# A transformer layer with self and cross attention: mask product over two chunks in one instruction, second transposition at the end of slot 2, output row ahead of the mask in slot 1

## The chip, the cores and the metric

The kernel runs on one core of one Trainium2 chip. A core has five engines that run their own instruction streams and meet only at semaphores: TensorE (PE in the profile; PEld is its loading of weights), VectorE (DVE), ScalarE (ACT), GpSimd (POOL) and SyncE (SP), which here issues the DMAs. The metric is the device time of one launch in microseconds (us); less is better.

## The reference, cut to what matters

```python
def layernorm(x, scale, bias):
    m = jnp.mean(x, axis=-1, keepdims=True)
    v = jnp.mean(jnp.square(x - m), axis=-1, keepdims=True)
    return (x - m) * jax.lax.rsqrt(v + EPS) * scale + bias
def attention(q, k, v, mask):                       # 16 heads of 32
    scores = jnp.einsum('bhqd,bhkd->bhqk', q, k) / jnp.sqrt(jnp.float32(HD))
    scores = scores * mask - 10000.0 * (1.0 - mask)
    probs = jax.nn.softmax(scores, axis=-1)
    return jnp.einsum('bhqk,bhkd->bhqd', probs, v)
...                                                 # x, ctx: (32, 128, 512)
qkv = layernorm(x, ln1_s, ln1_b) @ w_qkv + b_qkv    # self attention
x = x + merge_heads(attention(q, k, v, mask_self)) @ w_ao + b_ao
q = layernorm(x, ln2_s, ln2_b) @ w_q + b_q          # cross attention
k, v = split(ctx @ w_kv + b_kv)
x = x + merge_heads(attention(q, k, v, mask_cross)) @ w_co + b_co
h = layernorm(x, ln3_s, ln3_b)                      # MLP of width 2048
return x + gelu(h @ w1 + b1) @ w2 + b2
```

## The kernel before

The 32 sequences are taken two at a time: groups 0 to 15 are self attention, groups 16 to 31 cross attention, then an MLP stage takes four sequences at a time. Every matmul operand is split into a high and a low fp16 part, and a product is three passes (`PASSES`), so that TensorE has much to do. Because fp16 has a narrow range, the largest magnitudes of weights, inputs and norm rows are looked up (`look_self`, `look`, `scale_norm`) and turned into powers of two.

A group of the attention stages is eight **slots**, written out by hand for each engine in a function `slot(g, n, cur, prev, nxt)`. Slot n of group g does chunk n of the group (sequence n // 4, four heads out of 16), and beside it pieces of the groups next to it. `run` (L326) calls the slots in order, in part in hardware loops. What stands in a slot:

- PE: in slots 4 to 7 keys and queries of group g+1 (`keys`, `queries`, the tiles `a_ps_c` and `a_ps_q`, line L572), in slots 1 and 2 the values (`values`, L584), in slots 0 and 3 the output projection of group g-1 (`outputs`, L584), in slots 3 and 7 the scores (`scores`, L542, `a_ps_s`), in every slot the transposition of the probabilities of two slots ago (`transpose_probs`, L551), in slots 2 and 6 the product of probabilities and values (L563), and the transposition of the next group's normalised input (`flip_x`, L647), once for each of its two sequences. `flips` (L291) says in which slot these two stand, and whether before or behind the rest of the slot (`last`).
- DVE: in every slot the product of the scores with the mask, in place in PSUM (`scale_scores`, L870, 128 partitions by 4 heads by 128), the sum with the additive mask and the row maximum (`mask_scores`, L880), the reciprocal of the sums of two slots ago (`invert_sums`, L889), in slots 1 and 4 an output row of group g-1 (`output_row`, L897, `a_y_t`), the low parts of what was transposed (`low_flip`, L904 and L906), a look at or a split of a piece of weights (L1093, L1101), and the statistics and the centring of group g+2.
- ACT: exponentials with their sums (L758), copies out of PSUM (L749 probabilities, L772 keys and queries, L781 values) and the high parts of what was transposed (L788, L790).
- POOL: the probabilities times the reciprocal (`normalise`, L1253), which the transposition waits for, and half of the layer norm.

The chain on which much turns is in slot 4. `scores(g, 1)` ends slot 3 on PE. DVE's slot 4 waits for them, takes the mask product of chunk 4, and then `output_row(g - 1, 1)`, which reads `a_ps_q`. PE's `queries(g + 1, 0)` in slot 4 writes `a_ps_q` anew, and waits for that row:

```python
elif known(g, 2):
    pe.wait_ge(s["y_done"], at((g - 1) * GB))
```

In the same way `flip_x(g, 1)` waits until DVE has the low part of sequence 0 (`xTl_done`), since both go through `a_ps_c`. In groups 14 and 30, slot 3, DVE also scales the norm rows of the next stage (`input_scales`, with `scale_norm` in it).

At the start SP loads the two input tiles, the norm rows, then the weights of the keys (`load_raw(sp, WK, c)`, four of 256 KB), then the rest. DVE scales the norm rows, centres and normalises group 0, and then takes the largest magnitude of the weights of the keys (L1045).

## Time and profile before

| | us |
|---|---|
| median of 3 runs | 1778.62 (1777.15 to 1781.05) |
| the profiled execution | 1779.09 |
| its span, first to last instruction | 1777.3 |

| engine | busy, us | share of the span |
|---|---|---|
| PE | 1689.2 | 95% |
| ACT | 1036.9 | 58% |
| DVE | 1033.2 | 58% |
| POOL | 658.8 | 37% |

The attention stages take the span's first 1090 us or so and the MLP the rest. In the page's 40 slices PE is busy nine tenths or more everywhere but in the first one, which has three, the second, which has eight, and one around the change of stages, which has seven. A busy share of nine tenths still hides short waits between matmuls, so the rows below are mostly rows of time lines, in which an operation's start, its length and the idle time ahead of it can be read.

### The profile page before, as it was taken

What the parts mean: (1) busy time and instruction counts of PE and PEld (TensorE: products, weight loads), DVE (VectorE), ACT (ScalarE), POOL (GpSimd) and SP (SyncE); (2) the same over time, 40 slices, a digit from 0 to 9 for tenths busy, and PEclk for the clock granted to TensorE, in tenths of its full rate; (3) what the DMA queues carried; (4) which work ended last, traced back from release to release, by engine and by line L of the source; (5) the groups of instructions that cost most, each with busy time, mean ns of one, the idle gap of its engine ahead of it and who ended that gap; (6) DMA issues with size and microseconds to landing.
All of it is one profiled execution on the core that took longest, in us unless ns stands there. A gap on an engine that the chain in (4) does not pass through costs nothing. (4 is left out here: it accounts for less than half of the span.)

```text
span 1777.3 us, 40192 instructions
## 1 busy us (share of the span) xinstructions
PE 1689.2 (95%) x13342; PEld 1032.7 (58%) x13342; DVE 1033.2 (58%) x3584; ACT 1036.9 (58%) x3138; POOL 658.8 (37%) x812
## 2 busy tenths in 40 slices
PE   3899999999999999999999997999999999999999
PEld 2567676766766766767667663444444444444444
DVE  6877777777776677777777764623233332324221
ACT  3677777778877777777788865532323232323332
POOL 0456556565654554655555642202020201010110
PEclk9999999999999999999999999999999999999999
DMA  5332223222231232332222312310101020202010
GB/s 157 98 103 92 89 86 100 86 64 88 92 102 52 82 111 92 112 100 97 91 94 99 116 40 94 96 60 13 59 12 65 6 66 5 71 0 71 0 48 24
DMA packets 83236, 130.31 MB, mean 73 GB/s; under 512 B 14144, under 2 KB 22336, under 8 KB 83136
## 3 DMA queue, kind: packets, MB, share of 16 engines
q1 hardware_dynamic: 83136, 129.04, 22.6%
q8 instruction: 55, 0.90, 0.2%
q14 instruction: 45, 0.37, 0.1%
HBM read 103.83 MB, written 25.17 MB: 73 GB/s over the span
## 5 line engine op out<-in xcount | busy, mean ns | idle before, releaser
L1253 POOL TENSOR_TENSOR a_p_s<-a_p_s,a_rcp 128x512 f32<-128x512 f32 x256 | 266.6, 1041 | 444.5 <-DVE a_rcp L889 444.4
L758 ACT ACTIVATE a_p_s<-a_t_s,a_mx 128x128 f32<-128x128 f32 x1024 | 398.7, 396 | 10.0 <-DVE a_mx L880 10.0
L1437 PE MATMUL m_ps_y<-w,m_g_r 128*128 128x512 f16 x1536 | 353.2, 379 | 0.0
L1423 PE MATMUL m_ps_h<-mlp_xT,w 128*128 128x512 f16 x1536 | 349.8, 379 | 2.0 <-PEq L407 1.7
L1522 DVE SCALAR_TENSOR_TENSOR m_g_r<-m_g_t,up_by,m_g_r 128x512 f16<-128x512 f32 x128 | 103.3, 807 | 407.0 <-ACT m_g_r L1495 406.6
L1423 PEld LDWEIGHTS m_ps_h<-mlp_xT,w 128*128 128x128 f16 x1536 | 150.0, 98 | 182.3 <-issue 2.2
L1437 PEld LDWEIGHTS m_ps_y<-w,m_g_r 128*128 128x128 f16 x1536 | 150.2, 98 | 176.6 <-DVE m_g_r L1522 0.2
L880 DVE CUSTOM_DVE_ANT_0 a_t_s<-a_ps_s,a_m_add 128x128 f32<-128x128 f32 x1024 | 231.3, 282 | 6.2 <-DVE a_ps_s L870 6.1
L1478 ACT ACTIVATE m_g_t<-m_ps_h,bias_cols,back 128x512 f32<-128x512 f32 x128 | 99.4, 776 | 222.6 <-PE m_ps_h L1423 222.6
L870 DVE TENSOR_TENSOR a_ps_s<-a_ps_s,a_m_mul 128x512 f32<-128x512 f32 x256 | 176.2, 688 | 52.3 <-PE a_ps_s L542 51.9
L749 ACT COPY a_pT<-a_ps_t 128x512 f32<-128x512 f32 x256 | 149.0, 582 | 93.9 <-PE a_ps_t L551 93.8
L1495 ACT ACTIVATE m_g_r<-m_g_t,up_by 128x512 f16<-128x512 f32 x128 | 92.4, 722 | 188.1 <-PE m_ps_y L1437 186.3
L572 PE MATMUL a_ps_q<-a_xT,w 128*128 128x256 f16 x1536 | 191.1, 275 | 9.2 <-DVE a_y_t L897 6.1
L758 ACT ACTIVATION_READ_ACCUMULATOR a_p_s<-a_t_s,a_mx 128x1 f32 x1024 | 197.6, 193 | 0.0
L584 PE MATMUL a_ps_q<-w,a_cT 128*128 128x512 f16 x768 | 185.0, 381 | 5.7 <-ACT a_v_t L781 4.2
L1591 POOL TENSOR_TENSOR m_rstd<-m_mv,eps_t 128x1 f32<-128x1 f32 x28 | 5.4, 191 | 491.0 <-DVE m_mv L1539 491.0
L572 PEld LDWEIGHTS a_ps_q<-a_xT,w 128*128 128x128 f16 x1536 | 146.2, 98 | 40.7 <-DVE a_y_t L897 17.2
L551 PE MATMUL a_ps_t<-ident,a_p_s 128*128 128x128 f32 x1024 | 157.8, 277 | 11.8 <-POOL a_p_s L1253 11.8
L551 PEld LDWEIGHTS a_ps_t<-ident,a_p_s 128*128 128x128 f32 x1024 | 122.2, 142 | 48.4 <-POOL a_p_s L1253 27.5
L584 PEld LDWEIGHTS a_ps_q<-w,a_cT 128*128 128x128 f16 x768 | 71.1, 98 | 79.8 <-issue 4.9
L772 ACT ACTIVATE qk<-a_ps_q,bias_cols,back 128x256 f32<-128x256 f32 x128 | 72.2, 564 | 59.1 <-PE a_ps_q L572 58.1
L572 PE MATMUL a_ps_c<-a_xT,w 128*128 128x256 f16 x768 | 95.7, 275 | 6.7 <-DVE w L1191 4.8
(118 smaller groups left out, 2264.5 us busy)
## 6 DMA issues: line engine op xcount, KB each, us to landing
w_stage<-in_w SPq DMA_DIRECT2D x64, 256.0 KB, 3.3
a_x_t<-in_x SPq DMA_DIRECT2D x32, 256.0 KB, 2.6
a_res_t<-in_x SPq DMA_DIRECT2D x32, 256.0 KB, 3.1
x_after_self<-a_y_t SPq DMA_DIRECT2D x32, 256.0 KB, 2.0
w_stage<-in_ctx SPq DMA_DIRECT2D x32, 256.0 KB, 3.1
a_x_t<-x_after_self SPq DMA_DIRECT2D x32, 256.0 KB, 2.7
a_enc_t<-in_ctx SPq DMA_DIRECT2D x32, 256.0 KB, 3.5
a_res_t<-x_after_self SPq DMA_DIRECT2D x32, 256.0 KB, 2.9
```

Source lines behind the costliest of these rows:

```text
L551: last = nc.tensor.transpose(ps_t[:, j], p_s[:, n % 2, j], ident[:])
L572: last = nc.tensor.matmul((ps_c if unit == WK else ps_q)[:, 0:GB], weights(g, hw)[:, unit, kc, c * P:(c + 1) * P], xt[:, hx, kc], start=(k ...
L584: last = nc.tensor.matmul(bank, lhs(hx, kc), weights(g, hw)[:, unit, kc], start=(k == 0), stop=(k == 2 * n - 1))
L749: nc.scalar.copy(pT[:, n % KC], ps_t[:]).then_inc(s["pT_copied"], 1)
L758: last = nc.scalar.activation(p_s[:, n % 2, j], t_s[:, n % 2, j], ACT.Exp, scale=-1.0, bias=mx[:, n % 2, j:j + 1], accum_out=sums[:, n % 2 ...
L870: nc.vector.tensor_tensor(ps_s[:, :, c], ps_s[:, :, c], m_mul[:, b].unsqueeze(1).to_broadcast([P, HQ, P]), ALU.mult).then_inc(s["scaled"], 1)
L880: last = nc.vector.tensor_tensor_reduce(out=t_s[:, n % 2, j], in0=ps_s[:, j, c], in1=m_add[:, b], scale=-1.0, scalar=LEAST, op0=ALU.add, o ...
L1253: nc.gpsimd.tensor_tensor(p_s[:, n % 2], p_s[:, n % 2], rcp[:, n % 2].unsqueeze(2).to_broadcast([P, HQ, P]), ALU.mult).then_inc(s["normal" ...
L1423: last = nc.tensor.matmul(ps_h[j % 2][:], w1[hw][:, j // KC, kc, (j % KC) * P:(j % KC + 1) * P], xT[:, hx, kc], start=(k == 0), stop=(k == ...
L1437: last = nc.tensor.matmul(ps_y[b][:], g_r[:, j % 2, hg, b * P:(b + 1) * P], w2[hw][:, j // KC, j % KC], start=(j == 0 and x == 0), stop=(j ...
L1478: nc.scalar.activation(g_t[:, j % 2], ps_h[j % 2][:], ACT.Gelu_apprx_tanh, bias=bias_cols[:, UP, j:j + 1], scale=back[:, UP, 0:1]).then_in ...
L1522: nc.vector.scalar_tensor_tensor(out=g_r[:, j % 2, LO], in0=g_t[:, j % 2], scalar=up_by[:, SG:SG + 1], in1=g_r[:, j % 2, HI], op0=ALU.mult ...
```

## The change

Six edits, all in the attention stages:

1. `scale_scores` takes two chunks in one instruction (128 by 4 by 256), and is called in slots 0, 2, 4 and 6 only.
2. In self attention the second `flip_x` moves from slot 3, where it split the output projection in two, to the end of slot 2.
3. In slot 1 reciprocal and output row stand ahead of the mask, with no wait for the mask product between them.
4. In groups 14 and 30 `scale_norm` stays in slot 3, and the rest of `input_scales` moves to slot 5.
5. At the start SP loads the weights of the keys ahead of the norm rows.
6. At the start DVE looks at the weights of the keys before it scales the norm rows.

```diff
@@ flips @@
                 if not crosses(g + 1):
-                    return [("x", g + 1, n - 2)] if not last and n in (2, 3) else []
+                    return [("x", g + 1, int(last))] if n == 2 else []
@@ sync @@
-                    load_norm(sp, SELF)
                     for c in range(KC):
                         load_raw(sp, WK, c)
+                    load_norm(sp, SELF)
@@ vector: scale_scores @@
-                        nc.vector.tensor_tensor(ps_s[:, :, c], ps_s[:, :, c],
-                                                m_mul[:, b].unsqueeze(1).to_broadcast([P, HQ, P]),
-                                                ALU.mult).then_inc(s["scaled"], 1)
+                        nc.vector.tensor_tensor(ps_s[:, :, c:c + 2], ps_s[:, :, c:c + 2],
+                                                m_mul[:, b].unsqueeze(1).unsqueeze(1).to_broadcast([P, HQ, 2, P]),
+                                                ALU.mult).then_inc(s["scaled"], 2)
@@ vector: slot @@
-                        if cur:
+                        if n == 1 and prev:
+                            invert_sums(*lag(g, n, 2))
+                            output_row(g - 1, 0)
+                        if cur and n % 2 == 0:
                             scale_scores(g, n)
-                        if n == 1 and prev:
-                            if cur:
-                                dve.wait_ge(s["scaled"], at(slot_no(g, n)))
-                            invert_sums(*lag(g, n, 2))
-                        if n in (1, 4) and prev:
-                            output_row(g - 1, n // 4)
-
-                        if n % KC == 0 and cur and known(g, 1):
+                        if n == 4 and prev:
+                            output_row(g - 1, 1)
+
+                        if n % KC < 2 and cur and known(g, 1):
                             dve.wait_ge(s["scaled"], at(slot_no(g, n)))
                             dve.sem_inc(s["mask_begun"], 1)
-                        if n % KC and (cur if n >= 2 else prev and n != 1):
-                            if cur:
+                        if n % KC and (cur if n >= 2 else False):
+                            if cur and (n % KC > 1 or not known(g, 1)):
                                 dve.wait_ge(s["scaled"], at(slot_no(g, n)))
                             invert_sums(*lag(g, n, 2))
@@ vector: scales and start @@
                     def input_scales(st):
-                        scale_norm(st)
...
                         if (g, n) in ((NG - 2, 3), (gN - 2, 3)):
+                            scale_norm(CROSS if g < NG else UP)
+                        if (g, n) in ((NG - 2, 5), (gN - 2, 5)):
                             input_scales(CROSS if g < NG else UP)
...
+                    look_self((WK,), 0)
                     scale_norm(SELF)
...
-                    look_self((WK,), 0)
```

What this does to the order of instructions on an engine is seen in three places.

PE in the loop over self-attention groups, from the end of slot 2 to the start of slot 4; L647 is the second `flip_x`, L584 with `a_cT` the output projection. Before:

```order
L551 MATMUL a_ps_t<-ident,a_p_s 128x128 x4
...
L584 MATMUL a_ps_q<-w_0,a_cT 128x512 x6
...
L647 MATMUL a_ps_c<-ident,a_xn 128x128 x4
L584 MATMUL a_ps_q<-w_0,a_cT 128x512 x6
...
L551 MATMUL a_ps_t<-ident,a_p_s 128x128 x4
...
L542 MATMUL a_ps_s<-qk 128x128 x16
```

and in the changed kernel:

```order
L551 MATMUL a_ps_t<-ident,a_p_s 128x128 x4
...
L647 MATMUL a_ps_c<-ident,a_xn 128x128 x4
...
L584 MATMUL a_ps_q<-w_0,a_cT 128x512 x12
...
L551 MATMUL a_ps_t<-ident,a_p_s 128x128 x4
...
L542 MATMUL a_ps_s<-qk 128x128 x16
```

The second transposition now stands ahead of the whole output projection.

DVE in the same loop, from slot 2 to the output row of slot 4 (the rows of the mask are left out); L904 is the low part of a transposed input, L870 the mask product. Before:

```order
L904 TENSOR_TENSOR a_xT<-a_ps_c,a_xT 128x4x128
L870 TENSOR_TENSOR a_ps_s<-a_ps_s,a_m_mul 128x4x128
...
L889 RECIPROCAL a_rcp<-a_sums 128x4
...
L904 TENSOR_TENSOR a_xT<-a_ps_c,a_xT 128x4x128
L1093 TENSOR_REDUCE fresh<-w_stage 128x1
...
L889 RECIPROCAL a_rcp<-a_sums 128x4
...
L870 TENSOR_TENSOR a_ps_s<-a_ps_s,a_m_mul 128x4x128
L897 SCALAR_TENSOR_TENSOR a_y_t<-a_ps_q,back,a_res_t 128x512
```

and in the changed kernel, whose lines are one further on from here:

```order
L905 TENSOR_TENSOR a_xT<-a_ps_c,a_xT 128x4x128
...
L905 TENSOR_TENSOR a_xT<-a_ps_c,a_xT 128x4x128
...
L890 RECIPROCAL a_rcp<-a_sums 128x4
...
L1093 TENSOR_REDUCE fresh<-w_stage 128x1
...
L890 RECIPROCAL a_rcp<-a_sums 128x4
...
L871 TENSOR_TENSOR a_ps_s<-a_ps_s,a_m_mul 128x4x256
L898 SCALAR_TENSOR_TENSOR a_y_t<-a_ps_q,back,a_res_t 128x512
```

The product of slot 3 is gone, both low parts stand ahead of the reciprocal, and the product ahead of the output row is twice as wide.

DVE in group 0, slots 2 and 3, in the changed kernel: the second low part (L905) stands between a look at weights and the statistics, and the reciprocal of slot 3 behind both. Before, the second low part stood behind that reciprocal.

```order
L905 TENSOR_TENSOR a_xT<-a_ps_c,a_xT 128x4x128
L1089 TENSOR_REDUCE peaks<-w_stage 128x1
L905 TENSOR_TENSOR a_xT<-a_ps_c,a_xT 128x4x128
L923 BN_STATS a_stat<-a_x_t 128x6 x2
L890 RECIPROCAL a_rcp<-a_sums 128x4
```

## Rows read from the trace of the kernel before

**Rows 1.** The page, part 1: busy time, share of the span, instructions.
```profile
PE 1689.2 (95%) x13342; PEld 1032.7 (58%) x13342; DVE 1033.2 (58%) x3584; ACT 1036.9 (58%) x3138; POOL 658.8 (37%) x812
```

**Rows 2.** Time line of PE, group 6, slots 3 and 4: start, length, operation, [idle before].
```profile
249.16 1.47 PE L584 MATMUL a_ps_q<-w,a_cT 128*128 128x512 f16 x6 [0.24 <-ACT a_v_t L781]
...
253.83 1.49 PE L572 MATMUL a_ps_c<-a_xT,w 128*128 128x256 f16 x12
255.46 1.48 PE L572 MATMUL a_ps_q<-a_xT,w 128*128 128x256 f16 x12
```

**Rows 3.** Time line of DVE, the same slots.
```profile
251.72 0.69 DVE L904 TENSOR_TENSOR a_xT<-a_ps_c,a_xT 128x512 f16<-128x512 f32 x1 [1.42 <-ACT a_xT L788]
...
254.05 0.70 DVE L870 TENSOR_TENSOR a_ps_s<-a_ps_s,a_m_mul 128x512 f32<-128x512 f32 x1 [0.76 <-PE a_ps_s L542]
254.66 0.74 DVE L897 SCALAR_TENSOR_TENSOR a_y_t<-a_ps_q,back,a_res_t 128x512 f32<-128x512 f32 x1
```

**Rows 4.** Groups of DVE by shape: shapes, count, busy us, mean ns, idle before.
```profile
L870 DVE TENSOR_TENSOR a_ps_s<-a_ps_s,a_m_mul 128x512 f32<-128x512 f32 x256 | 176.2, 688 | 52.3 <-PE a_ps_s L542 51.9 <-DVE back L1081 0.2 <-DVE up_by L1028 0.2
...
L1035 DVE TENSOR_REDUCE part<-norm_row 128x2 f32<-128x1024 f32 x3 | 3.6, 1214 | 4.1 <-DMA norm_row<-in_ln_b 4.1
...
L1039 DVE TENSOR_SCALAR norm_row<-norm_row,up_by 128x1024 f32<-128x1024 f32 x3 | 2.3, 753 | 0.1
```

**Rows 5.** Waits of the whole span: total us, times, longest us.
```profile
PEld a_ps_q L572 <- DVE a_y_t L897: 17.2, 29, 3.5
...
PE a_ps_s L542 <- ACT qk L772: 7.4, 17, 1.1
```

**Rows 6.** Time line of PE, a cross-attention group, end of slot 3.
```profile
767.52 1.46 PE L584 MATMUL a_ps_q<-w,a_cT 128*128 128x512 f16 x6
768.96 0.66 PE L551 MATMUL a_ps_t<-ident,a_p_s 128*128 128x128 f32 x4
```

**Rows 7.** Time line of POOL, the same slot.
```profile
767.87 1.04 POOL L1253 TENSOR_TENSOR a_p_s<-a_p_s,a_rcp 128x512 f32<-128x512 f32 x1 [3.11 <-DVE a_rcp L889]
```

**Rows 8.** Time line of PE, slot 4 of groups 14 and 30.
```profile
509.03 1.48 PE L572 MATMUL a_ps_q<-a_xT,w 128*128 128x256 f16 x12 [2.88 <-DVE a_y_t L897]
...
1034.59 2.74 PE L572 MATMUL a_ps_q<-a_xT,w 128*128 128x256 f16 x12 [3.25 <-DVE a_y_t L897]
...
1040.53 1.47 PE L572 MATMUL a_ps_q<-a_xT,w 128*128 128x256 f16 x12
```

**Rows 9.** Windows: busy us of PE, PEld, DVE, ACT, POOL; PEclk; DMA share; GB/s.
```profile
1036.00:1038.00 2.00, 2.00 (x12) 1.63 (x10) 1.97 (x12) 0.56 (x1) 1.06 (x2) 0.50 0.46 132
```

**Rows 10.** Time line of DVE, group 30, end of slot 3 and start of slot 4.
```profile
1031.54 0.15 DVE L1149 TENSOR_TENSOR big<-power 128x1 f32<-128x1 f32 x1
...
1033.08 0.18 DVE L889 RECIPROCAL a_rcp<-a_sums 128x4 f32<-128x4 f32 x1 [0.23 <-DVE back L1157]
```

**Rows 11.** Time line of SP's DMA queue at the start.
```profile
2.59 3.37 SPq L202 DMA_DIRECT2D raw_wt<-in_w_qkv  x4
```

**Rows 12.** DMA issues of the first 6 us: count, size, us to landing.
```profile
norm_row<-in_ln_b SPq DMA_DIRECT2D x1, 256.0 KB, 7.2
```

**Rows 13.** Time line of DVE at the start.
```profile
9.32 1.22 DVE L1035 TENSOR_REDUCE part<-norm_row 128x2 f32<-128x1024 f32 x1 [4.08 <-DMA norm_row<-in_ln_b]
...
15.07 2.28 DVE L1045 TENSOR_REDUCE most_self<-raw_wt 128x1 f32<-128x2048 f32 x1
17.82 0.69 DVE L904 TENSOR_TENSOR a_xT<-a_ps_c,a_xT 128x512 f16<-128x512 f32 x1 [0.47 <-ACT a_xT L788]
```

**Rows 14.** Time line of PE, group 0, slots 2 and 3.
```profile
63.06 1.06 PE L647 MATMUL a_ps_c<-ident,a_xn 128*128 128x128 f32 x4
65.71 0.66 PE L551 MATMUL a_ps_t<-ident,a_p_s 128*128 128x128 f32 x4 [1.59 <-POOL a_p_s L1253]
```

**Rows 15.** Time line of DVE, the same slots.
```profile
62.45 1.27 DVE L922 BATCH_NORM_STATS2 a_stat<-a_x_t 128x6 f32<-128x512 f32 x2
...
64.36 0.18 DVE L889 RECIPROCAL a_rcp<-a_sums 128x4 f32<-128x4 f32 x1
```

## The prediction

> **What bounds the kernel now.** I read the page first: PE is busy for 95% of the span and every other engine for at most 58% [rows 1]. So the time is PE's work and the gaps in it. The change takes nothing from PE's work, it moves gaps. The gaps are found in PE's time line and in the view of waits, and for each the reader should ask which engine ends it last. Three kinds matter. In slot 4 the queries start 255.46, and the output row on DVE, which empties their bank, runs from 254.66 for 0.74, so to 255.40 [rows 2, 3]: PE waits for this row. The view of waits has 29 such waits of the weight load [rows 5], nearly one for each of the 30 groups, 1 to 30, that have this row and queries of a next group behind it. In slot 3 of self attention PE waits 0.24 for the copy of the values [rows 2]. At the end of slot 7 it waits for ACT's copy of the queries, 17 times, 7.4 us in all [rows 5].
>
> **Part 1, the mask product of two chunks.** In slot 4 DVE idles until the scores are there, takes the product at 254.05, and starts the output row 0.61 later [rows 3]. Nothing covers this: scores, product, row, queries are one chain, DVE idle ahead of it (0.76) and PE waiting at its end. In the changed kernel the product between them is twice as wide, so each group's queries come later by what 512 more elements cost. No row of before shows that product at 1024 elements. The bounds: a fp32 instruction over 128x1024 takes 753 ns as a product with a scalar in SBUF and 1214 as a reduction, and two of the present products would take 1376; the present one takes 688 [rows 4]. So +0.07 to +0.69. The reduction runs at the pace of the present product (512 more elements than 688 for 526 ns), the scaling at about twice it, and ours is a product of two tensors, like the 688. I take the reduction's pace: 1214 - 688 = 0.53. Over 30 groups: **+15.9**.
>
> The Trainium skill (VectorE: DVE Perf Modes, The perf-mode tier table) says that a product of two fp32 tensors, or one with an operand in PSUM, runs at one element a cycle only, while fp32 copies and scalings within SBUF reach two. By that rule the 753 is no model for this product; by the 753 the term would be some +2 instead. What it saves, one fixed cost for every two products, falls on DVE, which is busy 58%, and counts only where DVE is late.
>
> **Part 2, the second transposition at the end of slot 2.** It fills the time in which PE waits 0.24 for the values, and the output projection then runs in one piece. But DVE's reciprocal of slot 3 now stands behind the low part of this transposition, and the normalised probabilities for PE's transposition in slot 3 come just about when PE asks for them. I take -0.22 of the possible -0.24 (bounds 0 and -0.24) in groups 1 to 10: **-2.2**. In groups 11 to 14 a split of weights keeps DVE late in slot 2, the moved transposition waits for the first low part, and the rest of the slot with it: +0.25 each, **+1.0** (0 to +2). The idle 1.42 of DVE ahead of the low part [rows 3] moves with it and costs nothing.
>
> **Part 3, slot 3 without a product.** In cross attention the flips stay, but the reciprocal in slot 3 no longer stands behind a product. PE starts its transposition 1.44 after a projection of six whose twelve otherwise take 2.60, so 1.30 for six, right when POOL is done, 767.87 + 1.04 = 768.91 [rows 6, 7]. These 0.14 go in 14 groups: **-2.0** (0 to -2.2). Slot 1 has the output row earlier, but nobody waits there for it: the next user of the bank comes in slot 2. It is worth 0.6 once, in the first cross group, and some 0.5 where attention runs out and DVE is late; with 0.3 in group 1: **-1.4** (0 to -3), small terms, estimated from waits for POOL like the one of rows 14.
>
> **Part 4, groups 14 and 30.** In group 30 the small steps between 1031.54 and 1033.08 leave the chain to the output row [rows 10]: -1.54, against +0.53 that is counted already. The pause of 3.25 then gets near 2.3. After the pause of 3.25 the granted clock was 0.50, that is 1.2 instead of 2.4 GHz [rows 9], twelve matmuls took 2.74 instead of 1.47, and from 1034.59 to 1040.53 [rows 8] half of the time was lost to this: 2.9. After the pause of 2.88 in group 14 the twelve took 1.48 [rows 8], so the clock had held. A pause of 2.3 should hold it too. So -1.5 - 2.9 = **-4.4** (-1.0 if it falls anyway). In group 14 only one small step leaves the chain, some **-0.4**.
>
> **Parts 5 and 6, the start.** Before, the norm rows land at 9.32, 7.2 after their issue [rows 12, 13], and everything follows from there: scaling, centring, transposing. The look at the weights of the keys, 2.28 at 15.07, ran while DVE had to wait for ACT anyway, until 17.82 (0.47 were left) [rows 13]. So bringing it forward gains nothing. But four loads with 3.37 of issue time [rows 11] go ahead of the norm rows, which are then issued at 5.5 instead of 2.1. With the same 7.2 they land at 12.8: **+3.5**. The bounds: if the later issue is made up in part, they land at 10.7, and the look is over by about 11, +1.4 to +1.7; if they wait for all bytes ahead of them, +4.5. Nothing on DVE behind this has slack until the first scores.
>
> The Trainium skill (DMA: Bandwidth & Descriptors, Two DMAs through the same engine are not ordered) says that within one queue of a DMA engine descriptors start in order. By that the norm rows come behind the whole megabyte of weights; without it the delay would be near its lower bound.
>
> **Group 0.** Here the moved low part does harm. PE's second transposition runs 63.06 to 64.1 [rows 14], ACT needs some 0.6 for the high part and DVE as much for the low one (0.69 with its end [rows 3]), and only behind that stand the statistics, 1.27 [rows 15], and the reciprocal: at 66.5 instead of 64.36 [rows 15], **+2.1**. PE's pause of 1.59 [rows 14] becomes 3.7, longer than the 3.25 after which the clock fell, so I add what a fallen clock cost there, less a little since PE was slow here already: +2.5, and take off 0.3 for a wait in slot 7. **+4.3** (+1.5 to +5).
>
> **The sum.** 15.9 - 2.2 + 1.0 - 2.0 - 1.4 - 4.4 - 0.4 + 3.5 + 4.3 = **+14.3**. The profiled execution took 1779.09 (span 1777.3), so 1793.4; it lies 0.5 above the median of the runs, so the prediction is **1793**. The MLP keeps its work and its length.
>
> **Rivals.** (a) *The wide product is cheap.* If it costs near 753, part 1 is 30 x 0.07 = 2.1 instead of 15.9, and the sum is +0.5; with start and group 0 at their lower bounds (-4.9 together) it is -4.4: 1774, **faster**. The place is slot 4, the price is the width's, and it decides below about 0.2 a group. Against it speaks the 1214 of the reduction, for it only the 753 [rows 4]. (b) *ACT takes it up.* At the end of slot 7 PE waits 0.40 for ACT in many groups, 7.4 in all [rows 5]. If ACT doesn't move with PE, later queries eat this wait and a group loses 0.13: 30 x 0.13 = 4, sum +2.4, 1781, within the noise. Against it: ACT itself waits for PE's queries in slots 4 and 6, so the wait should come along. (c) *The start and group 0 are milder:* both at their lower bounds, +9.4, 1788. (d) *The clock falls in group 14 too.* Its pause of 2.88 grows by the wider product and by part 2, less the small step: some 3.3, about the 3.25 after which the clock fell. Then 2.9 more, 1796, and 1799 if group 30's falls too. That the change does nothing is out: the rows of its order show the product with 256 columns for each head.
>
> **How the numbers follow.** The forecast (1790 to 1795) has 0.43, (d) 0.17, (c) 0.18, (b) 0.12, (a) 0.10. The likeliest is 1793. From 1781 to 1798 it holds (b), (c), the forecast and most of (d), some 0.85; (a) is left out. A measurement of this kernel can tell about 0.2% from no change, 3.6 us. Faster: (a), 0.10. Same: (b), 0.12. Slower: the rest, 0.78.
>
> **What would show it.** The wide product at about 1.2 us; in slot 4 the output row 1.14 behind the product's start instead of 0.61, and PE's queries 0.06 behind its end; groups of self attention longer by 0.3 and of cross attention by 0.4; no wait for the values in slot 3; the norm rows landing near 13; in group 0 a pause near 3.7; in group 30 twelve queries in 1.48. It is wrong if the product takes under 1 us, if group lengths stay, or if the norm rows land before 10.

## The result, and the profile after

The changed kernel takes 1792.47 us in the median of 4 runs (1789.62 to 1794.14), the kernel before 1777.88 beside it (1776.42 to 1781.05). The ratio is 1.0071, 95% interval 1.0055 to 1.0086: slower by 0.7%, some 12.6 us by the ratio and 14.6 by the medians. The profiled execution took 1791.9 with a span of 1790.1, against a span of 1777.3 before. Four of the executions behind this document's tables, one of the kernel before and one each of three experiments, were slow ones at a lower clock (2211 to 2937 us), which the ratios leave out and which move no median by more than 0.7. The page of the changed kernel, part 1, answers [rows 1]:

```profile
PE 1685.9 (94%) x13342; PEld 1033.8 (58%) x13342; DVE 1008.7 (56%) x3456; ACT 1037.1 (58%) x3138; POOL 658.5 (37%) x812
```

DVE has 128 instructions and 24.5 us less, PE has as many instructions as before, and the time is longer. Less work on an engine at 58% did not shorten the whole.

**Slot 4.** The group of DVE's products by shape (shapes, count, busy us, mean ns) answers [rows 4]:

```profile
L871 DVE TENSOR_TENSOR a_ps_s<-a_ps_s,a_m_mul 128x1024 f32<-128x1024 f32 x128 | 156.6, 1223 | 76.9 <-PE a_ps_s L542 60.6 <-issue 15.4 <-DVE back L1081 0.2
```

One product takes 1223 ns, 535 more than the 688 before, close to the reduction's 526. (The Trainium skill, VectorE: DVE Perf Modes, The perf-mode tier table, has such a product at its slowest tier, 2293 ns for 2048 elements. That is 1070 more than our 1223 for 1024, twice the 535 for 512, so the trace agrees.) In the time lines of group 6, PE and then DVE, it delays the queries, as [rows 2, 3] and the first fence below, from the kernel before, show by comparison:

```profile
252.72 1.17 PE L542 MATMUL a_ps_s<-qk 32*128 32x128 f32 x32
```

The changed kernel, PE:

```profile
259.12 1.17 PE L542 MATMUL a_ps_s<-qk 32*128 32x128 f32 x32
...
262.46 1.48 PE L572 MATMUL a_ps_q<-a_xT,w 128*128 128x256 f16 x12 [0.75 <-DVE a_y_t L898]
```

The changed kernel, DVE:

```profile
260.52 1.23 DVE L871 TENSOR_TENSOR a_ps_s<-a_ps_s,a_m_mul 128x1024 f32<-128x1024 f32 x1 [1.45 <-PE a_ps_s L542]
261.66 0.74 DVE L898 SCALAR_TENSOR_TENSOR a_y_t<-a_ps_q,back,a_res_t 128x512 f32<-128x512 f32 x1
```

From the start of the scores, the product came at +1.33 before and at +1.40 after, the row at +1.94 and +2.54, the queries at +2.74 and +3.34. So a group loses 0.60: 0.53 by the width, and 0.07 because the wide product starts a little later behind the same scores. In the view of waits, PE and its weight load now wait 30 times for this row, and the sums answer [rows 5]:

```profile
PEld a_ps_q L572 <- DVE a_y_t L898: 33.6, 30, 3.4
...
PE a_ps_q L572 <- DVE a_y_t L898: 25.2, 30, 3.1
```

**Where the 12.8 of the spans lie.** The starts of the scores (L542) in PE's time line cut the program into half groups. Slots 4 to 7 are the stretch from the scores of sequence 1 to the next scores, slots 0 to 3 the other. The table has the mean length of a half in us, in the kernel before, the changed one, and five of the experiments below.

| stretch | before | changed | wide product alone | transposition alone | both | row first, on changed | row first, on before |
|---|---|---|---|---|---|---|---|
| first scores at | 46.74 | 47.91 | 45.72 | 46.88 | 45.28 | 47.86 | 45.86 |
| group 0, whole | 34.63 | 37.70 | 34.20 | 39.87 | 38.04 | 38.06 | 34.94 |
| groups 1-10, slots 0-3 | 15.78 | 15.65 | 15.78 | 16.39 | 15.65 | 15.65 | 15.78 |
| groups 1-10, slots 4-7 | 15.42 | 15.97 | 15.95 | 15.42 | 15.96 | 15.10 | 15.10 |
| groups 11-14, slots 0-3 | 15.84 | 15.62 | 15.84 | 16.50 | 15.64 | 15.63 | 15.87 |
| groups 17-29, slots 0-3 | 17.02 | 16.79 | 16.79 | 17.02 | 16.79 | 16.79 | 17.02 |
| groups 17-29, slots 4-7 | 15.37 | 16.00 | 16.00 | 15.37 | 16.01 | 15.26 | 15.17 |
| group 14, slots 4-7 | 18.42 | 20.33 | 20.65 | 17.81 | 20.78 | 18.92 | 19.51 |
| group 30, slots 4-7 | 21.19 | 17.41 | 20.69 | 18.31 | 20.47 | 17.27 | 17.81 |

**Start.** DVE's time line, and then SP's queue, answer [rows 11, 13]; the last row (count, size, us to landing) answers [rows 12]:

```profile
8.21 2.29 DVE L1045 TENSOR_REDUCE most_self<-raw_wt 128x1 f32<-128x2048 f32 x1 [3.32 <-DMA raw_wt<-in_w_qkv]
10.53 1.22 DVE L1035 TENSOR_REDUCE part<-norm_row 128x2 f32<-128x1024 f32 x1
```

```profile
1.65 1.85 SPq L202 DMA_DIRECT2D raw_wt<-in_w_qkv  x4
...
4.01 0.43 SPq L218 DMA_DIRECT2D norm_row<-in_ln_b  x1
```

```profile
norm_row<-in_ln_b SPq DMA_DIRECT2D x1, 256.0 KB, 5.5
```

The four loads took 1.85 to issue instead of 3.37, and the norm rows landed 5.5 behind their issue instead of 7.2, at 9.5. They had landed when the look was done (the second DVE row has no wait). So between these two traces the first scores come 1.2 later, and what the reduction waited for is the end of the look.

The other traces of this record show that the pair is not a typical one. Eight executions have the loads and the look as before: there the reduction over the norm rows starts at 7.88 to 9.46 (median 8.47), and the first scores come at 45.28 to 46.88 (median 46.01), so the trace of the kernel before, with 9.32 and 46.74, is a late one. Five have parts 5 and 6: 9.96 to 10.58 (median 10.05), and 47.43 to 48.32 (median 47.91). By the medians the start is 1.9 later.

**Group 0**, slot 3, answers [rows 14, 15]: DVE, PE, and the window behind (columns as in [rows 9], so the granted clock is the third number from the end).

```profile
66.80 0.16 DVE L890 RECIPROCAL a_rcp<-a_sums 128x4 f32<-128x4 f32 x1
```

```profile
68.14 1.12 PE L551 MATMUL a_ps_t<-ident,a_p_s 128*128 128x128 f32 x4 [3.79 <-POOL a_p_s L1254]
```

```profile
68.00:70.00 2.00, 1.86 (x19) 1.54 (x22) 0.59 (x4) 0.71 (x2) 1.33 (x4) 0.50 0.24 52
```

The pause is 3.79 instead of 1.59 and the granted clock behind it is 0.50 (from 65.7 to 72.5), which is 1.2 instead of 2.4 GHz. In the kernel before it was low in this group too, for a shorter time and earlier, ahead of the pause (from 60.9 to 64.3):

```profile
62.00:64.00 2.00, 2.00 (x9) 1.52 (x8) 2.00 (x4) 1.28 (x3) 0.00 (x0) 0.50 0.20 32
```

So only a part of the longer pause is DVE's. Counted from the first scores, the reciprocal comes at 18.89 instead of 17.62, and PE's transposition at 20.22 instead of 18.97: 1.3 later. The rest of the 2.20 is that PE, at the full clock, was done earlier with what stands ahead of the pause.

**Groups 14 and 30**, slot 4, PE, with the window behind group 14's pause; they answer [rows 8, 9]:

```profile
518.65 1.81 PE L572 MATMUL a_ps_q<-a_xT,w 128*128 128x256 f16 x12 [3.12 <-DVE a_y_t L898]
...
1049.83 1.49 PE L572 MATMUL a_ps_q<-a_xT,w 128*128 128x256 f16 x12 [2.34 <-DVE a_y_t L898]
```

```profile
520.00:522.00 2.00, 2.00 (x12) 1.65 (x10) 1.00 (x10) 1.21 (x3) 1.74 (x2) 0.50 0.49 139
```

The clock fell in group 14, where it had held before (as the prediction's rival (d) has it), and held in group 30, where it had fallen.

**Cross attention**, end of slot 3, POOL and PE, answers [rows 6, 7]: POOL is done at 846.45, and PE starts 1.29 behind the projection of 845.80 instead of 1.44.

```profile
845.41 1.04 POOL L1254 TENSOR_TENSOR a_p_s<-a_p_s,a_rcp 128x512 f32<-128x512 f32 x1 [2.88 <-DVE a_rcp L890]
```

```profile
845.80 1.46 PE L584 MATMUL a_ps_q<-w,a_cT 128*128 128x512 f16 x6
847.09 0.60 PE L551 MATMUL a_ps_t<-ident,a_p_s 128*128 128x128 f32 x4
```

### The profile page after: what moved, and what is told of

Read it like the earlier page. It is cut to its first block and busy times, and to the rows that moved or that the text cites. A ratio compares the mean times of both kernels' runs of the same rounds, so it can differ in the third digit from the quotient of the medians.

```text
span 1790.1 us, 40223 instructions
## 1 busy us (share of the span) xinstructions
PE 1685.9 (94%) x13342; PEld 1033.8 (58%) x13342; DVE 1008.7 (56%) x3456; ACT 1037.1 (58%) x3138; POOL 658.5 (37%) x812
## 5 line engine op out<-in xcount | busy, mean ns | idle before, releaser
L871 DVE TENSOR_TENSOR a_ps_s<-a_ps_s,a_m_mul 128x1024 f32<-128x1024 f32 x128 | 156.6, 1223 | 76.9 <-PE a_ps_s L542 60.6
L584 PE MATMUL a_ps_q<-w,a_cT 128*128 128x512 f16 x768 | 182.7, 381 | 1.8 <-DVE a_cT L907 1.4
L584 PEld LDWEIGHTS a_ps_q<-w,a_cT 128*128 128x128 f16 x768 | 71.9, 98 | 76.5 <-DVE a_cT L907 1.7
```

The source lines that it names most:

```text
L584: last = nc.tensor.matmul(bank, lhs(hx, kc), weights(g, hw)[:, unit, kc], start=(k == 0), stop=(k == 2 * n - 1))
L871: nc.vector.tensor_tensor(ps_s[:, :, c:c + 2], ps_s[:, :, c:c + 2], m_mul[:, b].unsqueeze(1).unsqueeze(1).to_broadcast([P, HQ, 2, P]), ALU ...
```

## The experiments

The kernel before ran beside each set of kernels, on the same chip; its medians were 1780.41, 1779.54, 1778.90 and 1779.10. A gain or loss in us is the ratio's, times 1779. All rows but two are clear of zero; parts 5 and 6, and part 5 alone, are not.

| kernel | median, us | ratio to before (95%) | us |
|---|---|---|---|
| before + wide product (part 1) | 1792.65 | 1.0075 (1.0061 to 1.0088) | +13.3 |
| before + transposition (part 2) | 1791.39 | 1.0066 (1.0052 to 1.0080) | +11.8 |
| before + both | 1795.66 | 1.0092 (1.0076 to 1.0107) | +16.4 |
| changed, narrow product | 1789.15 | 1.0053 (1.0040 to 1.0067) | +9.4 |
| before + start (parts 5, 6) | 1779.91 | 1.0008 (0.9999 to 1.0017) | +1.4 |
| before + loads (part 5) | 1779.57 | 1.0002 (0.9993 to 1.0011) | +0.3 |
| before + scales (part 4) | 1775.83 | 0.9980 (0.9970 to 0.9989) | -3.6 |
| changed, old group 0 | 1790.31 | 1.0061 (1.0047 to 1.0075) | +10.9 |
| changed, row first | 1769.57 | 0.9945 (0.9932 to 0.9959) | -9.8 |
| before, row first | 1770.41 | 0.9959 (0.9945 to 0.9972) | -7.3 |
| all together | 1764.04 | 0.9915 (0.9899 to 0.9930) | -15.1 |

**The wide product alone.**

```diff
-                        nc.vector.tensor_tensor(ps_s[:, :, c], ps_s[:, :, c],
+                        nc.vector.tensor_tensor(ps_s[:, :, c:c + 2], ps_s[:, :, c:c + 2],
...
-                        if cur:
+                        if cur and n % 2 == 0:
                             scale_scores(g, n)
```

> The kernel before, with the mask product of two chunks (part 1) alone. Theory (the chain scores, product, output row, queries in slot 4 carries the whole cost): in every group the queries of slot 4 start 0.6 later, as in the traces of before and after (idle ahead of the queries 0.92 instead of 0.32), so 30 x 0.6 = +18; in group 14 the pause goes from 2.88 to about 3.4 and the granted clock may fall, up to +2 more: 1796 to 1798. Rival (the cost comes from the moved transpositions, the start and the clock, and the fixed cost saved on DVE pays for the wide product): less than +8, so under 1786.

It measured +13.3 (1792.65, where 1796 to 1798 was expected). In the view of waits, PE's wait for the row is that of the changed kernel:

```profile
PE a_ps_q L572 <- DVE a_y_t L897: 27.1, 30, 4.0
```

The cost in slots 4 to 7 is there in full (15.95 against 15.42, 16.00 against 15.37). It is under the expected 18 because slots 0 to 3 of cross attention give back 0.23 each and group 16 1.2, which the expectation had left out. The rival, under +8, is out.

**The narrow product in the changed kernel.**

```diff
-                        nc.vector.tensor_tensor(ps_s[:, :, c:c + 2], ps_s[:, :, c:c + 2],
+                        nc.vector.tensor_tensor(ps_s[:, :, c], ps_s[:, :, c],
...
-                        if cur and n % 2 == 0:
+                        if cur:
                             scale_scores(g, n)
```

> The changed kernel with the mask product of one chunk in every slot again, all other parts kept (part 1 undone). Theory (chain in slot 4): the idle time ahead of the queries of slot 4 falls from 0.92 to 0.32 or so, 30 x 0.6 = -18 against the changed kernel, and group 14 keeps its clock (-1.5): 1773 to 1775, a little faster than before. Rival (the other parts carry the cost): still 1785 or more.

This expectation failed: 1789.15, not 1774, and by the time alone the rival (1785 or more) would stand. The queries' wait went as foretold (they start 2.74 behind the scores again, and slots 4 to 7 of groups 1 to 10 take 15.45), but another came:

```profile
PE a_ps_t L551 <- POOL a_p_s L1254: 25.2, 31, 4.5
```

Before, PE waited 11.8 us for POOL there, and in the changed kernel 8.8. Slots 0 to 3 of groups 1 to 10 take 16.38 in this run, against 15.65 in the changed kernel. So the parts are not independent, and the next run says which of them does this.

**The transposition alone.**

```diff
-                    return [("x", g + 1, n - 2)] if not last and n in (2, 3) else []
+                    return [("x", g + 1, int(last))] if n == 2 else []
```

> The kernel before, with the second transposition at the end of slot 2 (part 2) alone. Theory from the two traces: groups 1 to 10 gain no more than 0.1 each (-1), since DVE still has the product and now the low part ahead of the reciprocal of slot 3, and group 0 loses 1.7 to 3: +1 to +3, 1779 to 1781. Rival (the prediction's own term): -0.22 in each of groups 1 to 10, so -2.2, +1.0 in groups 11 to 14 and +4.3 in group 0: +3 with group lengths of self attention down by 0.2.

Both accounts failed: +11.8. Slots 0 to 3 of groups 1 to 10 take 16.39, as in the run before. One group's slots 2 and 3, DVE, then POOL, then PE, show why:

```profile
226.74 0.69 DVE L904 TENSOR_TENSOR a_xT<-a_ps_c,a_xT 128x512 f16<-128x512 f32 x1 [1.43 <-ACT a_xT L788]
227.35 0.69 DVE L870 TENSOR_TENSOR a_ps_s<-a_ps_s,a_m_mul 128x512 f32<-128x512 f32 x1
228.07 0.18 DVE L889 RECIPROCAL a_rcp<-a_sums 128x4 f32<-128x4 f32 x1
```

```profile
228.33 1.04 POOL L1253 TENSOR_TENSOR a_p_s<-a_p_s,a_rcp 128x512 f32<-128x512 f32 x1 [3.70 <-DVE a_rcp L889]
```

```profile
229.42 0.66 PE L551 MATMUL a_ps_t<-ident,a_p_s 128*128 128x128 f32 x4 [0.75 <-POOL a_p_s L1253]
```

DVE waits 1.43 for ACT before the second low part. What stands behind it in DVE's order is late from there on: the product, the reciprocal, POOL's multiplication, PE's transposition. PE waits 0.75. Counted from a group's first scores (group 6), the reciprocal comes at 14.47 instead of 12.34 and PE's transposition at 15.82 instead of 15.23; the half group is 0.61 longer in the mean of groups 1 to 10 (16.39 against 15.78). The 1.42 of idle DVE in [rows 3], which the prediction let move at no cost, costs here.

**Both.** This run says whether that account holds: the wide product takes slot 3's product out of the way.

```diff
-                    return [("x", g + 1, n - 2)] if not last and n in (2, 3) else []
+                    return [("x", g + 1, int(last))] if n == 2 else []
...
-                        nc.vector.tensor_tensor(ps_s[:, :, c], ps_s[:, :, c],
+                        nc.vector.tensor_tensor(ps_s[:, :, c:c + 2], ps_s[:, :, c:c + 2],
...
-                        if cur:
+                        if cur and n % 2 == 0:
```

> The kernel before with parts 1 and 2 alone (product of two chunks, second transposition at the end of slot 2). If the parts added up as they measured alone (+13.3 and +11.8 here), +25: 1805. Theory (part 2 costs 0.61 in slots 0 to 3 of each self group only while the product stands ahead of the reciprocal in slot 3; part 1 takes the product out of slot 3): +13 from part 1, -0.13 in each of groups 1 to 14, and 3 to 4 for group 0, so about +15: 1794 to 1796.

It measured +16.4 (1795.66), as this account has it, where the two alone sum to +25.1. DVE and PE in one group:

```profile
254.20 0.69 DVE L904 TENSOR_TENSOR a_xT<-a_ps_c,a_xT 128x512 f16<-128x512 f32 x1 [1.43 <-ACT a_xT L788]
254.81 0.17 DVE L889 RECIPROCAL a_rcp<-a_sums 128x4 f32<-128x4 f32 x1
```

```profile
253.38 2.75 PE L584 MATMUL a_ps_q<-w,a_cT 128*128 128x512 f16 x12
256.15 0.66 PE L551 MATMUL a_ps_t<-ident,a_p_s 128*128 128x128 f32 x4
```

The reciprocal is 0.61 behind the low part instead of 1.33, PE has no recorded wait, and slots 0 to 3 are at 15.65. The saving over the sum by halves is 10 x 0.74 + 4 x 0.86 = 10.8, and group 0 gives 1.4 more; the times, with their scatter, show 8.7.

This run says one thing more. It lacks parts 3 to 6, and yet all its half groups are within 0.1 of the changed kernel's, but for groups 0, 14 and 30. So outside those groups part 3 brought nothing that can be seen: what slots 0 to 3 of cross attention and of group 16 gain is there with the wide product alone.

**The start, in two steps.** The run of parts 5 and 6 has both edits below, the run of part 5 alone only the loads:

```diff
-                    load_norm(sp, SELF)
                     for c in range(KC):
                         load_raw(sp, WK, c)
+                    load_norm(sp, SELF)
...
+                    look_self((WK,), 0)
                     scale_norm(SELF)
...
-                    look_self((WK,), 0)
```

> The kernel before, with the changed start alone (parts 5 and 6: weights of the keys loaded ahead of the norm rows and looked at first). Theory from the trace of after: the look ends at 10.5, the norm rows are there by then, the first scores come 1.2 later: +1.2, 1779. Rival (the prediction's term): norm rows land 3.5 later, +3.5, 1781.4.

> The kernel before with the changed order of the loads alone (weights of the keys ahead of the norm rows, part 5); the look at these weights stays behind the normalisation. In the changed kernel the norm rows were there by the end of the look at 10.53 at the latest, so when they landed is hidden by the look. Theory (the loads cost little by themselves, the position of the look sets the start): the norm rows land between 9.3 and 10.3, the reduction over them starts by then, the first scores come 0 to 1.0 later than in the kernel before. Rival (the prediction's term: landing follows the later issue, 7.2 behind it): the norm rows are issued at 4.0 and land at 11.2, so this run starts later than the one with the look moved too, by +1.9 against before. Time: 1779 to 1780 or 1781; the trace tells more than the times here.

DVE's time line, with parts 5 and 6 and then with part 5 alone:

```profile
7.72 2.29 DVE L1045 TENSOR_REDUCE most_self<-raw_wt 128x1 f32<-128x2048 f32 x1 [2.75 <-DMA raw_wt<-in_w_qkv]
10.04 1.22 DVE L1035 TENSOR_REDUCE part<-norm_row 128x2 f32<-128x1024 f32 x1
```

```profile
9.56 1.22 DVE L1035 TENSOR_REDUCE part<-norm_row 128x2 f32<-128x1024 f32 x1 [4.56 <-DMA norm_row<-in_ln_b]
```

The times (+0.3, with -1.2 to +2.0, and +1.4, with -0.2 to +3.0) can't be told from zero, but they shut out the prediction's +3.5. In all five traces with parts 5 and 6 the reduction starts when the look ends, and the norm rows had landed by then (4.9 to 5.5 behind an issue at 4.01), so there the look sets the start.

What the order of the loads costs by itself isn't settled. With the loads alone the norm rows land at 9.56 and the first scores come at 46.97. Against the trace of the kernel before (9.32, 46.74) that is 0.2, against the medians of the eight traces with the old order (8.47, 46.01) it is 1.0, and both values are above all eight. It is one trace, and the landing of the eight scatters by 1.6.

**The scales alone.**

```diff
-                        scale_norm(st)
...
                         if (g, n) in ((NG - 2, 3), (gN - 2, 3)):
+                            scale_norm(CROSS if g < NG else UP)
+                        if (g, n) in ((NG - 2, 5), (gN - 2, 5)):
                             input_scales(CROSS if g < NG else UP)
```

> The kernel before, with the rest of the input scales in slot 5 of groups 14 and 30 (part 4) alone. Theory: in group 30 the pause of 3.25 falls to about 1.7 and the granted clock stays at 1.00, -1.5 and -2.9; in group 14 the pause falls from 2.88 by 0.4: -4.8, 1773. Rival (the clock falls in group 30 anyway, or the steps come back as a wait in slot 5): -1.5 or less, over 1776.

It measured -3.6 (1775.83, where 1773 was expected), with this in groups 14 and 30 on PE:

```profile
508.06 2.74 PE L572 MATMUL a_ps_q<-a_xT,w 128*128 128x256 f16 x12 [2.46 <-DVE a_y_t L897]
...
1033.51 1.48 PE L572 MATMUL a_ps_q<-a_xT,w 128*128 128x256 f16 x12 [1.68 <-DVE a_y_t L897]
```

The pauses shrank as predicted. But in group 14 the clock fell after a pause of 2.46, where it had held after 2.88.

**The kernel before once more.** The same instructions in another execution:

> The kernel before once more, unchanged, for one look. In its first trace the clock held after the pause of 2.88 in group 14 and fell after the pause of 3.25 in group 30; in the run with the changed start alone the same two pauses had it the other way round. If the length of the pause decides, this trace shows group 30 at 21.19 from scores to scores and group 14 at 18.42 as before. If it is decided by something that differs from execution to execution, one of the two differs by 1 to 3, with the same pauses and the same instructions.

PE in groups 14 and 30, and windows of both (columns as in [rows 9]):

```profile
508.70 2.74 PE L572 MATMUL a_ps_q<-a_xT,w 128*128 128x256 f16 x12 [2.87 <-DVE a_y_t L897]
...
1035.45 1.48 PE L572 MATMUL a_ps_q<-a_xT,w 128*128 128x256 f16 x12 [3.25 <-DVE a_y_t L897]
```

```profile
508.00:510.00 2.00, 1.30 (x7) 0.93 (x8) 2.00 (x10) 0.00 (x0) 0.48 (x1) 0.50 0.25 97
```

```profile
1036.00:1038.00 2.00, 2.00 (x21) 1.83 (x20) 1.97 (x10) 1.02 (x3) 0.20 (x1) 1.00 0.44 144
```

The other way round from [rows 8, 9], at the same pauses. Slots 4 to 7 take 19.72 in group 14 (18.42 in the first trace) and 18.32 in group 30 (21.19). So the clock's fall after a pause of this size differs from execution to execution of one program, and costs 1.3 in the one place and 2.9 in the other. The two pauses of the kernel before stand also in the runs of the start and of the loads: of the four traces, three fall in group 14 and hold in group 30. Only the first trace of the kernel before, from which the prediction was made, has it the other way round. The Trainium skill (TensorE: Matmul & The Clock Gate, The HAM clock gate) says that the moments at which activity is judged run free of the kernel; this pair of traces agrees with that, and doesn't prove it.

The times bear this out. In 55 executions of the kernel before, the mean granted clock of the whole was 0.991 to 0.995. The 32 with 0.993 have a median of 1779.5 us, the 16 with 0.995 one of 1777.4, and the three with 0.991 one of 1781.3.

**Group 0 as before, in the changed kernel.**

```diff
+                    if isinstance(g, int) and g == 0:
+                        return [("x", g + 1, n - 2)] if not last and n in (2, 3) else []
                     return [("x", g + 1, int(last))] if n == 2 else []
```

> The changed kernel with the transpositions of group 0 where they stood before (slots 2 and 3), all other groups as changed. Theory (the second low part stands ahead of statistics and reciprocal on DVE, PE pauses 3.8 and its clock falls): group 0 gives back the 3.1 that it lost beyond the start: 1789.4. Rival (group 0 loses by the wide product or the row, not by the transposition): under 1 given back, over 1791.5.

```profile
66.06 0.66 PE L553 MATMUL a_ps_t<-ident,a_p_s 128*128 128x128 f32 x4 [1.23 <-POOL a_p_s L1256]
```

PE's pause of 3.79 is 1.23 in this trace, its transposition starts 18.63 behind the first scores instead of 20.22, and group 0 takes 34.11 instead of 37.70. So 1.6 of the 3.6 is the order on DVE. The other 2.0 goes with the clock, which was low early in the group here and behind the pause in the changed kernel: the run of all parts together, below, has its transposition at 18.63 too, the clock low behind it, and takes 37.00. The times (+10.9 and +12.6, with 2.5 and 2.8 to either side) settle nothing.

**The row ahead of the product**, in the changed kernel (and in the same way in the kernel before):

```diff
+                        if n == 4 and prev:
+                            output_row(g - 1, 1)
                         if cur and n % 2 == 0:
                             scale_scores(g, n)
-                        if n == 4 and prev:
-                            output_row(g - 1, 1)
```

> The changed kernel with the output row of slot 4 ahead of the mask product; the row needs the projection that ends in slot 3, not the scores, so it can run while DVE idles for the scores. Theory (chain in slot 4): no idle time ahead of the queries of slot 4, 30 x 0.92 = -27 against the changed kernel, in groups 14 and 30 some 1.2 more each with the clock held: about 1765, faster than both kernels. Rival (another wait stands right behind: ACT's copy of the keys or queries, or the probabilities late because the product is late on DVE): a gain of under 15, so over 1777, with new waits of PE for ACT or POOL in slots 4 to 7.

> The kernel before, with the output row of slot 4 ahead of the mask product and nothing else. Theory (chain in slot 4): the idle 0.32 ahead of the queries goes in 30 groups, -9.6; in groups 14 and 30 the row is 0.7 earlier, and in group 30 the clock may hold, up to -2.9 more: 1764 to 1768. Rival (the row is not what ends the wait, or the idle comes back at the end of slot 7 as a wait for ACT's copy): within 3 of before.

They measured -9.8 and -7.3 against before, so -22.4 against the changed kernel for the first. Both are large gains, and both fall short of what was expected (1769.57 for 1765, 1770.41 for 1764 to 1768). DVE and PE in group 6 of the first:

```profile
254.75 0.75 DVE L898 SCALAR_TENSOR_TENSOR a_y_t<-a_ps_q,back,a_res_t 128x512 f32<-128x512 f32 x1
256.23 1.23 DVE L871 TENSOR_TENSOR a_ps_s<-a_ps_s,a_m_mul 128x1024 f32<-128x1024 f32 x1 [0.73 <-PE a_ps_s L542]
```

```profile
257.26 1.47 PE L572 MATMUL a_ps_q<-a_xT,w 128*128 128x256 f16 x12
```

The row runs while DVE would idle for the scores (254.83), and the queries start 2.43 behind the scores. The 30 waits for the row are 2:

```profile
PE a_ps_q L572 <- DVE a_y_t L898: 3.2, 2, 2.0
```

Groups 1 to 10 and 17 to 26 gain what the wait was: 0.87 and 0.90 in the mean, though in 17 to 26 the row ends later, on a busier DVE, and the product starts at +1.72 instead of +1.40. Groups 11 to 13 gain only 0.57 and groups 27 to 29 only 0.17. In these DVE has a split of weights besides, and in 27 to 29 PE now waits for the probabilities, as here in group 28:

```profile
968.45 0.66 PE L551 MATMUL a_ps_t<-ident,a_p_s 128*128 128x128 f32 x4 [0.58 <-POOL a_p_s L1253]
```

In group 12 the same transposition comes 0.25 later than in the changed kernel, with no recorded wait. So the rival's mechanism is there, in these six groups, and leaves the rest of the gain. With the row first, the wide product costs nothing in slots 4 to 7 of most groups (15.10 with either width in groups 1 to 10, 15.00 in 17 to 26), and it costs 0.29 in groups 11 to 13 and 0.39 in 27 to 29, while slots 0 to 3 keep its gain.

**All together:** row first, wide product, transposition moved but in group 0, the start of before, and the norm rows' scaling of groups 14 and 30 behind the row in slot 4.

```diff
-                        if (g, n) in ((NG - 2, 3), (gN - 2, 3)):
+                        if (g, n) in ((NG - 2, 4), (gN - 2, 4)):
                             scale_norm(CROSS if g < NG else UP)
```

> The run with the output row ahead of the mask product, and besides: group 0 with its old transpositions, the start as before, and the scaling of the norm rows in groups 14 and 30 behind the row and the mask of slot 4 instead of in slot 3. Theory, in groups from the traces: group 0 -3.6, start -1.2 to -2, the pauses of 1.99 and 1.22 ahead of the queries of groups 14 and 30 go: -3.2; sum -8 on 1769.6: 1761 to 1762. Rival (the scaled norm rows are late in slot 4 and hold up the centring, or DVE's lateness comes back as a wait for probabilities): over 1766.

1764.04 us, faster than both kernels. It is 5.3 below the run with the row first, not 8. By the half groups the start gives 1.5 (1.2 to 2 was expected), group 0 gives 1.0 (3.6 was expected), and groups 14 and 30 together give 0.6 (3.2 was expected): 1.3 gained in the one and 0.7 lost in the other. The spans of the two traces differ by 3.5 in all. PE's time line in groups 14 and 0 has the rest:

```profile
509.27 0.66 PE L553 MATMUL a_ps_t<-ident,a_p_s 128*128 128x128 f32 x4 [1.98 <-POOL a_p_s L1255]
```

```profile
64.94 1.12 PE L553 MATMUL a_ps_t<-ident,a_p_s 128*128 128x128 f32 x4 [2.19 <-POOL a_p_s L1255]
```

In group 14 the pause of 1.99 for the row is one of 1.98 for the probabilities, whose reciprocal now stands behind the scaling: the wait moved, as the rival had it, though the half group is still 1.3 shorter. In group 0 a pause of 2.19 stayed and the clock was low behind it, so the group took 37.00. The run with the old group 0 in the changed kernel has the same order there and took 34.11 with the clock low earlier; the 2.9 between them covers what is missing of the gain expected in group 0.

## Why the prediction was right, and where it was not

The forecast was 1793 and the result 1792.47. The spans, +12.8, split as follows; a term's measure is the difference of the half groups.

| term | predicted | measured |
|---|---|---|
| wide product, 30 groups | +15.9 | +17.8 |
| transposition, groups 1-10 | -2.2 | -1.3 |
| transposition, groups 11-14 | +1.0 | -0.9 |
| cross attention, slots 0-3 | -2.0 | -3.2 |
| small ones (group 16) | -1.4 | -1.2 |
| group 30, beside the product | -4.4 | -4.4 |
| group 14, beside the product | -0.4 | +1.3 |
| start | +3.5 | +1.2 |
| group 0 | +4.3 | +3.1 |
| the rest, behind the last scores | 0 | +0.4 |
| sum | +14.3 | +12.8 |

The total is closer than its terms: they miss by -2.3 to +1.9 each, and the misses cancel. That it came within 1 us is in part luck.

**Right.** That slot 4 decides, by the chain scores, product, row, queries. The runs show it from both sides: the product alone brings the wait, and the row moved out of the chain takes it away with the wide product still there. Of the 12.8, the wide product's 17.8 is the greatest term by far. The choice of the reduction's pace was right to 9 ns in 535. ACT's wait at slot 7 came along as it was (7.6 us against 7.4 in [rows 5]), so rival (b) fell, and rival (a) fell with the 1223 ns.

**Mis-sized.** *The product, 0.53 for 0.60:* the later start of 0.07 was not foreseen. *The start:* the step "with the same 7.2 they land at 12.8" failed twice, in the issue time of 1.85 instead of 3.37, and in the landing 5.5 behind the issue. The prediction had named a landing before 10 as a sign of being wrong, and they landed at 9.5. The lower bound (+1.4 to +1.7, the look over by 11) was nearly the result, which is +1.2 between the two traces and +1.9 by the medians of all. Neither value was one to build on: with the old order the issue took 1.88 to 3.72 in eight traces, and the second norm row landed 5.7 to 7.3 behind its issue. The rule cited there from the Trainium skill (DMA: Bandwidth & Descriptors, Two DMAs through the same engine are not ordered), that descriptors start in order, did not give the time: behind a megabyte of weights the row took 4.9 to 5.5 from issue to landing in six traces, so less than ahead of it. *Group 0:* the pause grew by 2.20, near the predicted 2.1, but not for its reason alone: the reciprocal came 1.3 later and not 2.1, and the rest is that PE reached the pause sooner. The clock was low in group 0 before too, so the 2.5 for it was too much. *Groups 11 to 14:* the step that a late DVE would hold up the rest of the slot failed; they gained 0.22 each in the mean. *Groups 1 to 10:* -0.13, since POOL's probabilities are now the last by a little, as in the fence of both parts, where PE starts 2.77 behind a projection that otherwise takes 2.60. *Cross attention:* the 0.14 came in groups 17 and 26 to 30, and 0.29 in groups 18 to 25. The prediction put this and the small terms down to part 3; they come with part 1, which takes the product out of slots 1 and 3, and the 1.2 of group 16 is whole in the run of the wide product alone (19.80 against 20.99), where the prediction had 0.6.

*Group 14:* the step that only a small step leaves the chain and the clock holds, -0.4, failed. The pause came to 3.12 and the clock fell: rival (d), which had 0.17, happened, and the terms that came out lower hid it in the time. Against the forecast it cost 1.7 and not 2.9.

**Wrong in its reason, and not in its size.** In group 30 the pause falls by 1.57 with part 4 alone (3.25 to 1.68; 1.54 was predicted), and the other 2.9 is the clock. The prediction read a rule from two pauses, "3.25 falls, 2.88 holds". It isn't one: of one program, two executions have it either way. Group 30's -4.4 came true by luck, because the one trace of before had the low clock there and that of after had not. Where the clock behaves alike in both traces, part 4's direct gain by pauses is 1.55 in group 30 and 0.2 to 0.4 in group 14 (18.32 to 16.76, and 19.72 or 19.89 to 19.50). Its measured -3.6 leaves 1.7 for a clock that falls less often. The interval (-5.3 to -2.0) alone doesn't secure that, but the clock of its executions points there: seven of ten had a mean of 0.996 or 0.997, which none of the 55 of the kernel before reached.

**Not seen at all.** The prediction costed part 2 at -0.22 a group with the product gone from slot 3, which is part 1's doing. Alone it costs +0.61, because a wait of DVE for ACT moves ahead of the reciprocal. The text says that this idle 1.42 moves and costs nothing; that is true only while no product stands between the low part and the reciprocal. The sum came out since all parts were made together.

## What to carry over

An instruction merged to save its fixed cost is longer where it stands. If it stands in a chain that the bounding engine waits for, the whole width is paid there, so look first for what in that chain needn't stand behind it: moving the row was worth 22 us in the changed kernel and 7 in the kernel before, where the six edits together cost 13. Cost edits together and apart; here two of them summed to 25 us alone and to 16 together. And don't take a step of the clock in one trace for a property of the code: look at the same kernel twice.

## What the runs showed of the hardware

- In groups 14 and 30 of the fourteen traces the granted clock held at 1.00 behind all eight pauses of 1.2 to 2.28 us and fell to 0.50 behind all four of 3.44 to 3.95 us. Behind the sixteen of 2.30 to 3.25 us it fell eight times and held eight times. One program had both outcomes at the same two places (2.87 and 2.88 us; 3.25 us). There a fall cost 1.3 and 2.9 us.
- A fp32 product in PSUM over 128x1024 took 1223 ns, over 128x512 688 ns.
- The second of two loads of 256 KB for the norm rows, issued at 2.12 us ahead of a megabyte of weights, landed 5.7 to 7.3 us behind its issue in eight traces; issued at 4.01 behind the megabyte it landed 4.9 to 5.5 behind its issue in six.
- Issuing the four loads of 256 KB for the weights took 1.88 to 3.72 us behind the norm rows' loads in eight traces, and 1.85 ahead of them in six.
